# Graph attention with layer norm on eight cores: fewer folds on GpSimd, normalisation moved to ScalarE, one transfer for a burst's weights, new orders

## What was changed

Bursts 0 to 2 (`b < FOLDED_ONCE`) are folded once and VectorE reduces the half instead of the quarter. GpSimd normalises graph 0 alone, ScalarE graphs 1 to 6. The weights of a burst are laid out so that one transfer spreads them in place of four. Every engine's order of calls is changed.

```diff
+    FOLDED_ONCE = 3
-    ACT_FIRST = 3
+    ACT_FIRST = 1
 # spread_weights
-                by_row = weight_rest[b].rearrange("(i j) a r -> j i (a r)", j=RG)
-                for j in range(RG):
-                    rows = weightT[b % 2][j * D:(j + 1) * D, :].rearrange("p (i q) -> p i q", i=BURST)
-                    sp.dma_start(rows, by_row[j:j + 1, 0:BURST, :].to_broadcast([D, BURST, N]))\
-                        .then_inc(weight_loaded[b % 2], DMA)
+                by_row = weight_rest[b, 0:SLOTS].rearrange("(j i c) a r -> j c (i a r)", j=RG, c=1)
+                sp.dma_start(weightT[b % 2][:, :], by_row.to_broadcast([RG, D, BURST * N]))\
+                    .then_inc(weight_loaded[b % 2], DMA)
 # fold_scores
-                if folds > 2:
-                    pool.wait_ge(quartered, folds - 2)
+                if 0 < b <= FOLDED_ONCE:
+                    pool.wait_ge(sum_done, b)
+                elif b:
+                    pool.wait_ge(quartered, folds - 2 - 2 * FOLDED_ONCE)
...
+                if b < FOLDED_ONCE:
+                    return
                 pool.wait_ge(halved, folds)
-                if b >= 2:
+                if b >= FOLDED_ONCE + 2:
                     pool.wait_ge(sum_done, b - 1)
 # find_zero_rows
-                dve.tensor_reduce(score_sum[:, :], quarter[n], AX.X, ALU.add).then_inc(sum_done, 1)
+                folds = half if b < FOLDED_ONCE else quarter[n]
+                dve.tensor_reduce(score_sum[:, :], folds, AX.X, ALU.add).then_inc(sum_done, 1)
 # head_weights
-                    dve.tensor_tensor(weight_pad[:, 0:SLOTS], nonzero[n][:, :], recip[:, :], ALU.mult).then_inc(padded, 1)
+                    pad = weight_pad[:, 0:SLOTS].rearrange("p (j i) -> p i j", j=RG)
+                    dve.tensor_tensor(pad, nonzero[n][:, :].rearrange("p (i j) -> p i j", j=RG),
+                                      recip[:, :].rearrange("p (i j) -> p i j", j=RG), ALU.mult).then_inc(padded, 1)
 # TensorE's order
             project_q(0, 2)
+            project_k(0, 2)
             scores(1)
-            project_k(0, 2)
             turn_probs(1)
             project_v(0)
             turn_probs(2)
+            project_v(1)
+            project_v(2)
             scores(2)
-            project_v(1)
             turn_probs(3)
-            project_v(2)
             project_q(1, 0)
+            project_v(3)
             turn_probs(5)
             project_k(1, 0)
             turn_probs(7)
-            project_v(3)
+            project_k(1, 1)
             scores(3)
-            project_k(1, 1)
             burst_times_v(0)
             turn_probs(9)
+            project_q(1, 1)
             project_k(1, 2)
             turn_probs(11)
-            project_q(1, 1)
...
             project_v(5)
-            turn_probs(15)
             burst_times_v(2)
             scores(5)
+            turn_probs(15)
+            project_v(6)
             turn_probs(16)
-            project_v(6)
             project_out(0)
+            project_v(7)
             turn_probs(17)
-            project_v(7)
+            project_out(1)
             turn_probs(18)
-            project_out(1)
+            burst_times_v(3)
             turn_probs(19)
-            burst_times_v(3)
...
+            turn_last_weights(1)
             last_times_v(1)
-            turn_last_weights(1)
 # ScalarE's order, its end
             exponentials(23)
+            copy_last_weights(0)
+            normalise(1)
             copy_probs(22)
-            copy_last_weights(0)
+            normalise(2)
             copy_probs(23)
 # GpSimd's order, its end
             normalise(1)
+            add_bo(4)
             low_heads(4)
-            add_bo(6)
+            add_bo(5)
             normalise(2)
             normalise(3)
+            add_bo(6)
+            add_bo(7)
             normalise(4)
             normalise(5)
-            add_bo(7)
             normalise(6)
             normalise(7)
```

More of the change, by code:

```diff
@@ L49, in graph_attention_layernorm @@
     stages = [("q", 0, 1), ("k", 0, 1), ("q", 0, 2), ("k", 0, 2), ("v", 0), ("v", 1), ("v", 2), ("q", 1, 0),
-              ("k", 1, 0), ("v", 3), ("k", 1, 1), ("k", 1, 2), ("q", 1, 1), ("q", 1, 2), ("v", 4), ("v", 5),
+              ("v", 3), ("k", 1, 0), ("k", 1, 1), ("q", 1, 1), ("k", 1, 2), ("q", 1, 2), ("v", 4), ("v", 5),
               ("v", 6), ("out", 0), ("v", 7), ("out", 1), ("out", 2), ("out", 3), ("out", 4), ("out", 5), ("out", 6),
@@ L286, in _ @@
             load_xb(1)
-            save_weights(0)
             save_blocks(0)
             save_blocks(1)
+            save_weights(0)
+            spread_weights(0)
             place_blocks(0)
-            spread_weights(0)
             place_blocks(1)
+            save_blocks(2)
             save_weights(1)
-            save_blocks(2)
+            spread_weights(1)
+            save_weights(2)
+            place_blocks(2)
             save_blocks(3)
-            place_blocks(2)
-            spread_weights(1)
+            spread_weights(2)
             save_blocks(4)
-            save_weights(2)
             place_blocks(3)
-            spread_weights(2)
+            place_blocks(4)
             save_weights(3)
-            place_blocks(4)
             spread_weights(3)
             save_weights(4)
+            spread_weights(4)
             store(0)
-            spread_weights(4)
             store(1)
@@ L399, in _ @@
             fold_scores(0, 0)
+            fold_scores(0, 1)
             wv_low()
-            fold_scores(0, 1)
             split_x1(0)
-            fold_scores(1, 0)
             split_x1(1)
             split_x1(2)
+            fold_scores(1, 0)
+            add_bo(0)
             fold_scores(1, 1)
-            add_bo(0)
             add_bo(1)
@@ L411, in _ @@
             fold_scores(2, 1)
+            add_bo(3)
             wo_low()
+            fold_scores(3, 0)
             low_heads(0)
-            fold_scores(3, 0)
             fold_scores(3, 1)
             low_heads(1)
-            add_bo(3)
             fold_scores(4, 0)
@@ L421, in _ @@
             fold_scores(5, 0)
-            add_bo(4)
             normalise(0)
-            add_bo(5)
             fold_scores(5, 1)
@@ L621, in _ @@
             project_v(5)
-            turn_probs(15)
             burst_times_v(2)
             scores(5)
+            turn_probs(15)
+            project_v(6)
             turn_probs(16)
-            project_v(6)
             project_out(0)
+            project_v(7)
             turn_probs(17)
-            project_v(7)
+            project_out(1)
             turn_probs(18)
-            project_out(1)
+            burst_times_v(3)
             turn_probs(19)
-            burst_times_v(3)
+            project_out(2)
             turn_probs(20)
-            project_out(2)
+            burst_times_v(4)
             turn_probs(21)
-            burst_times_v(4)
             project_out(3)
+            turn_probs(22)
             turn_last_weights(0)
-            turn_probs(22)
             last_times_v(0)
@@ L736, in _ @@
             wv_high_parts()
+            copy_probs(0)
             exponentials(1)
-            copy_probs(0)
             x1_high_part(0)
             keep_q(0, 2)
+            x1_high_part(1)
             exponentials(2)
             copy_probs(1)
+            x1_high_part(2)
             exponentials(3)
             exponentials(4)
-            x1_high_part(1)
             copy_probs(2)
-            x1_high_part(2)
+            wo_high_parts()
             exponentials(5)
@@ L750, in _ @@
             copy_probs(3)
+            keep_q(1, 0)
             exponentials(7)
             copy_probs(5)
-            keep_q(1, 0)
             exponentials(8)
@@ L757, in _ @@
             exponentials(10)
-            wo_high_parts()
             exponentials(11)
             copy_probs(9)
+            keep_q(1, 1)
             exponentials(12)
             exponentials(13)
+            copy_probs(11)
+            keep_q(1, 2)
             exponentials(14)
-            keep_q(1, 1)
-            keep_q(1, 2)
-            copy_probs(11)
+            copy_probs(13)
             exponentials(15)
-            copy_probs(13)
             exponentials(16)
             copy_probs(14)
+            exponentials(17)
             copy_probs(15)
-            exponentials(17)
+            exponentials(18)
             copy_probs(16)
-            exponentials(18)
             exponentials(19)
             copy_probs(17)
+            exponentials(20)
             copy_probs(18)
-            exponentials(20)
+            exponentials(21)
             copy_probs(19)
-            exponentials(21)
             copy_probs(20)
+            exponentials(22)
             copy_probs(21)
-            exponentials(22)
             exponentials(23)
+            copy_last_weights(0)
+            normalise(1)
             copy_probs(22)
-            copy_last_weights(0)
+            normalise(2)
             copy_probs(23)
@@ L844, in find_zero_rows @@
```

(48 more changed lines are left out.)

## What the kernel has to compute

```python
x: (64, 128, 384)   adj: (64, 128, 128)   12 heads of 32   all float32
def ref(x, adj):
    q = (x @ Wq.T).reshape(b, n, 12, 32)
    k = (x @ Wk.T).reshape(b, n, 12, 32)
    v = (x @ Wv.T + bv).reshape(b, n, 12, 32)
    scores = einsum('bqhd,bkhd->bhqk', q, k) * 384 ** -0.5 + (adj + adj)[:, None]
    row_nonzero = any(scores != 0, axis=-1, keepdims=True)
    p = nan_to_num(softmax(where(row_nonzero, scores, -inf)))
    return einsum('bhqk,bkhd->bqhd', p, v).reshape(b, n, 384) @ Wo.T + bo
out = layernorm(x + ref(x, adj), eps=1e-5)
```

## Where the time went without the edit

| what | value |
|---|---|
| time, median of 2 runs | 89.36 us (89.29 to 89.44) |
| profiled execution: its own time, its span | 89.6 us, 87.8 us |
| spans of the cores; granted TensorE clock | 86.5 to 87.8 us; 0.978 to 0.991 |
| busy: TensorE, VectorE, ScalarE, GpSimd | 79.2, 64.9, 63.7, 60.0 us |
| start of TensorE's first projection; start and length of its last matmul | 9.81 us; 81.84 us, 0.34 us |
| residual of graph 7 starts; last normalisation ends | 82.60 us; 85.40 us |

### Profiler output for the unedited kernel

The page is one execution under the profiler, slowest core; times in us unless marked ns, Lnnn a source line. Parts: engine busy times, 40 slices in busy tenths (PEclk is TensorE's granted clock), DMA queues, the critical chain, the costliest instruction groups (busy, mean ns, idle before and its releaser), DMA issues.

```text
span 87.8 us, 2380 instructions; the slowest of 8 cores (86.5 to 87.8 us)
## 1 busy us (share of the span) xinstructions
PE 79.2 (90%) x732; PEld 67.0 (76%) x732; DVE 64.9 (74%) x293; ACT 63.7 (73%) x239; POOL 60.0 (68%) x77
## 2 busy tenths in 40 slices
PE   5987799999999999999999999799999999999400
PEld 5964478778998978887888799599998998978200
DVE  0044665935986995947999579999899999899740
ACT  5224753999799999999998867679769599216330
POOL 3000007789993999993998419993989989888840
PEclk9999999999999999999999999999999999999965
DMA  1979899999895006356724455500454212022323
GB/s 19 239 174 268 225 337 260 277 202 161 185 363 228 13 0 246 67 138 127 273 66 68 137 166 128 63 4 0 84 128 136 69 58 89 12 90 85 133 86 144
DMA packets 11297, 12.17 MB, mean 139 GB/s; under 512 B 1812, under 2 KB 8980, under 8 KB 11284
## 3 DMA queue, kind: packets, MB, share of 16 engines
q1 hardware_dynamic: 11284, 12.01, 51.3%
HBM read 9.04 MB, written 2.97 MB: 137 GB/s over the span
## 4 chain that ended last, share of the span: by engine, by line
POOL 37%; ACT 19%; PE 16%; issue 15%; DMA 7%; SPq 2%; POOLq 1%; DVE 1%; ACTq 0%
ACT probs L685 13%; POOL folded L335 9%; DMA neg_scores<-x_turned 7%; POOL xT_lo L367 6%; POOL rstd L378 5%; PE ps_proj L462 5%; POOL xb L325 4%; POOL folded L340 4%; PE ps_scores L511 3%; POOL w_lo L362 2%; POOL z L387 2%; ACT probsT L694 2%; POOL shift L382 2%; PE ps_proj L448 2%; POOL var_eps L373 2%
## 5 line engine op out<-in xcount | busy, mean ns | idle before, releaser
L685 ACT ACTIVATE probs<-neg_scores,neg_max 128x128 f32<-128x128 f32 x96 | 37.2, 394 | 3.0 <-DVE neg_max L830 3.0
L830 DVE CUSTOM_DVE_ANT_0 neg_scores<-ps_scores,adj_sb 128x128 f32<-128x128 f32 x96 | 21.2, 285 | 4.8 <-PE ps_scores L511 3.7
L685 ACT ACTIVATION_READ_ACCUMULATOR probs<-neg_scores,neg_max 128x1 f32 x96 | 18.6, 193 | 0.0
L448 PE MATMUL ps_proj<-w_hi,xT_hi 128*128 128x384 f32 x48 | 17.5, 364 | 0.0
L335 POOL TENSOR_TENSOR folded<-neg_scores 128x512 f32<-128x512 f32 x12 | 15.4, 1285 | 2.1 <-DVE neg_max L830 2.1
L450 PE MATMUL ps_proj<-w_lo,xT_hi 128*128 128x384 f32 x48 | 16.2, 337 | 0.0
L449 PE MATMUL ps_proj<-w_hi,xT_lo 128*128 128x384 f32 x48 | 16.1, 336 | 0.0
L694 ACT ACTIVATE probsT<-ps_probsT 128x512 f32<-128x512 f32 x19 | 11.2, 588 | 6.3 <-PE ps_probsT L523 6.2
L523 PE MATMUL ps_probsT<-ident,probs 128*128 128x128 f32 x76 | 11.7, 277 | 0.5 <-ACT probsT L694 0.5
L523 PEld LDWEIGHTS ps_probsT<-ident,probs 128*128 128x128 f32 x76 | 8.8, 140 | 2.9 <-ACT probs L685 1.1
L350 POOL TENSOR_TENSOR w_lo<-folded,w_hi 128x768 fp32r<-128x768 f32 x1 | 1.8, 1840 | 12.2 <-ACT w_hi L662 12.2
(11 more groups left out here) (79 smaller groups left out, 147.3 us busy)
## 6 DMA issues: line engine op xcount, KB each, us to landing
xb<-x_rows SPq DMA_DIRECT2D x2, 768.0 KB, 17.8
out<-z SPq DMA_DIRECT2D x8, 192.0 KB, 1.9
blocks_rest<-blocks SPq DMA_DIRECT2D x5, 256.0 KB, 2.3
probsT<-blocks_rest SPq DMA_DIRECT2D x20, 64.0 KB, 2.3
weightT<-weight_rest SPq DMA_DIRECT2D x20, 64.0 KB, 2.5
neg_scores<-x_turned SPq DMA_DIRECT2D x3, 256.0 KB, 4.8
neg_scores<-w_qk SPq DMA_DIRECT2D x6, 128.0 KB, 5.8
x_raw<-x_turned SPq DMA_DIRECT2D x1, 768.0 KB, 12.5
```

The lines of the kernel that those rows point to most:

```text
L448: pe.matmul(dst, lhs_hi(c), rhs_hi(c), start=(c == 0), stop=False)
L685: ex = act.activation(of_head(probs[:, s % PROBS, :, :], s, j), scored, ACT.Exp, bias=neg_max[n][:, h:h + 1], scale=-1.0, accum_out=prob_s ...
L830: op = dve.tensor_tensor_reduce(neg_scores[n][:, h, :], ps_scores[j][:, i * N:(i + 1) * N], adj_sb[:, G, :], -2.0, NEG_INIT, ALU.add, ALU.min,
```

## Expected

TensorE was taken to set the time from about 10 to 82 us. Gains of 0.5 + 0.2 + 0.2 + 0.35 = 1.25 us, less 0.2 for new short waits, gave 88.3 us, between 87.2 and 89.7.

## On the chip

Run time went up by 9.5%.

The changed kernel takes 98.04 us (median of 12 runs, 97.24 to 100.48) and the kernel before 89.48 us (10 runs, 89.08 to 90.02): the ratio is 1.0945, with a 95% interval of 1.0901 to 1.0989. It is slower by 9.5%. In some executions of every kernel the cores of one die show a lower granted clock and the time is longer: medians and ranges here count all executions, ratios and their intervals only the others. The profiled execution took 97.69 us and its slowest core, number 6, had a span of 96.1 us.

What follows compares the result with a forecast made beforehand.

Steps and rivals of the forecast that it cites:

- The single transfer shortens what is off the path.: Spreading a burst's weights by one transfer was to shorten only work TensorE does not wait for, weigh_heads excepted; no size given.
- The slower side that was named: VectorE's longer reductions, earlier keep_v and find_zero_rows delay scores and turn_probs: 90.3 us; slower by over 2% had chance 0.07.
- VectorE's reductions: Three reductions over twice the elements add up to 2.0 us of VectorE work, to be done while TensorE waits for nothing.
- SyncE's order had no price: The forecast sum held no term for the changed order of SyncE's calls.
- TensorE's 0.5 us at turn_probs(15): TensorE's wait for ScalarE's copy goes, as the call now stands behind burst_times_v(2) and scores(5): 0.5 us gained.
- the net gain of 1.05 us: Whole kernel: forecast gains of 1.25 us, less 0.2 us set against them for new short waits.
- two fewer alternations of projections and float32 work: On TensorE, fewer switches between the two kinds of work gain perhaps 0.2 us, by estimate.
- The tail: After TensorE's last matmul, moving add_bo(7) ahead of normalise(4) lets residual 7 start sooner: some 0.35 us gained.
- TensorE's wait ahead of the last output projection (0.2 us): Last weights turned ahead of last_times_v(1) bring weigh_last(1) sooner, so the wait of project_out(7) goes: 0.2 us gained.
- Work taken from GpSimd: Six second folds, 4.4 us, and two normalisations leave GpSimd; TensorE does not wait for it, so hardly any gain.

## Looking back

### Why the prediction was wrong

**The main cause.** One transfer spreads a burst's weights in place of four, and its access pattern has an outermost count of 4 (four groups of heads, each repeated for 32 partitions), where each of the four old ones had 32. The kernel before with this alone changed took 97.38 us beside 89.94 us, some 7 us slower (7.4 or 6.3 us, by which executions are counted); the changed kernel with four transfers put back took 92.15 us beside the same 89.94 us, only 2.2 us slower where the whole change costs 8.6 us.

The cost has two parts. First, the transfer itself lands late while the queue is full. The second burst's four landed 4.7 us after their first issue in the kernel before; one took at most 6.3 us with it alone changed, at most 6.1 us in the changed kernel and 7.2 us in the changed kernel with SyncE's old order. For the last of these bursts, with less on the queue, there is little between them: one took 5.0 to 5.3 us, four 4.5 and 5.2 us. With the single transfer alone in the kernel before, VectorE waits 6.4 us for weights in four waits, where it waited 1.6 us in one, and TensorE waits 1.9 us for GpSimd's low parts of heads that VectorE weighted late, 1.5 us for a copy by VectorE and 1.0 us for ScalarE. Second, where many transfers follow it on the queue, they land late too. In the changed kernel the saves of turned blocks land in 5.1 us by the median instead of 2.3, one save of 16 KB of weights in 4.99 us, and TensorE waits 4.2 us for a placed cell and then works at 1.2 GHz until about 66 us. Which part reaches TensorE depends on the orders: with the single transfer alone the saves had their old median of 2.3 us.

Two transfers with an outermost count of 2 took 112.13 us beside 92.55 us, and the changed kernel with four of a count of 32 and rows of 2 KB took 91.48 us beside 89.94 us: the loss follows the outermost count and neither the size nor the number of the transfers. The packets of the whole kernel even took less engine time in total (41.9 us of 16 engines against 45.0). A load shared unevenly among the engines would fit that, but the profile has no row for a single DMA engine, so this last step is argued and not shown.

The Trainium skill, DMA: Bandwidth & Descriptors, section "Rules for kernel authors", states that "an outermost dim of size c < 16" confines a whole DMA to at most c engines. By that rule the single transfer runs on at most 4 of the 16 engines and each of the two on at most 2; the order of the times here, count 32 fast, 4 slow, 2 slowest, agrees.

**"The single transfer shortens what is off the path."** This is the step that failed, and it brings most of the loss. The single transfer was given no term in the sum, and neither the shape of its pattern nor what stands behind it in the queue was looked at. The one place that it set apart, VectorE's weighting of the heads, waits for this transfer: 6.4 us in place of 1.6 us where nothing else was changed. The slower side that was named, all of VectorE's reductions on the path for 90.3 us, was another mechanism.

**SyncE's order had no price.** It is a second step that failed, and the smaller one. The changed order holds the save of the fourth moved cell back behind the placing of the third, so even with four transfers TensorE waits 2.15 us for a burst's placed cells, and the kernel is 2.6% over the one before (1.0189 to 1.0338). With SyncE's old order as well it is 1.1% over (0.9994 to 1.0221), measured on another chip; the wait is gone from the trace, but the two intervals overlap, so the size of this part is not settled. With the old order and the single transfer the kernel took 96.26 us beside 89.94 us, still 6.8% over. The account of the change says that each spread stands right behind its save of weights; for the third burst that is not so, as the placing of the third moved cell and the save of the fourth stand between them.

**TensorE's 0.5 us at turn_probs(15).** The wait for ScalarE's copy ahead of turning the 16th cell was to go by the new order. It went, and others stand elsewhere: with four transfers and the old SyncE order TensorE waits 1.02 us ahead of scores(5) for VectorE's last biased cell and 0.58 us for a placed cell. Of the net gain of 1.05 us that was forecast nothing is seen there. A removed wait on a full engine was counted as gained, although VectorE was 9 us busy in 10 and its list had been made longer ahead of that call.

**VectorE's reductions.** The three reductions over twice the elements were put at up to 2.0 us more work; one of twice the elements takes 1.22 us in place of 0.68 us, so three cost 1.6 us. The size was about right and this is not the main cause; how much of the 1.02 us above is theirs was not tried. Nor were the new orders of the other engines tried one by one, so the 0.2 us for two fewer alternations of projections and float32 work has no run of its own.

**The tail.** Two gains were forecast there. The residual of graph 7 was to start without waiting for GpSimd's add_bo(7) (0.35 us), and it does. But the time from TensorE's last matmul to the end of the last normalisation is 3.36 us after the change and was 3.22 us before. GpSimd now does add_bo(6) and add_bo(7) in one piece of 1.99 us ahead of normalise(4), and its short operations for graphs 4 to 7 follow each other 1.27 to 1.37 us apart with no rest, so VectorE waits 1.47 us for the last reciprocal root where it waited 0.94 us. TensorE's wait ahead of the last output projection (0.2 us), which was to go, is still 0.2 us.

**What held.** Work taken from GpSimd was to bring nearly nothing, since TensorE does not wait for it: GpSimd is 5.4 us less busy (60.0 to 54.6 us), and no run shows a gain.

### What to carry to other kernels

Before merging transfers, look at the outermost count of both access patterns: here a merge of four into one took three issues away and lost 7 to 8% as the count fell from 32 to 4. A slow transfer on a shared queue is paid for by the engine that waits for it and by its neighbours, so price it by both, and read the landing times of the unchanged transfers too. On an engine that is full, a wait that an order removes is only gained if the engine that feeds the next call is early too.

### What the runs showed of the hardware

The total packet time of the queue and the time of the kernel moved in opposite directions (45.0, 41.9 and, with two transfers, 37.8% of 109.9 us, so 41.5 us of 16 engines, for times of 89.5, 98.0 and 112.1 us), so a low DMA share is no sign that DMA doesn't hold a kernel up. In the changed kernel a 16 KB save issued behind a single transfer, eight placings and a save of 256 KB took 4.99 us to land; one issued at 72.33 us, with a single transfer on its way but little else, took 2.10 us.

After the idle stretch of 4.2 us TensorE's next matmuls ran at about half rate, with a granted clock of 0.50 (1.93 us against 1.08 us for one burst), which raised the price of that wait from 4.2 us to about 6.4 us. With four transfers of 2 KB rows a wait of 2.47 us was followed by the same 1.93 us, and with the old four transfers one of 2.15 us by 1.08 us.
